# Attention A's step in new slots: the router's units, the weighing and the sends moved in a hand-written order

## The chip, the cores and the metric

The program runs on one core of a Trainium2 chip. The metric is the device time of one execution in microseconds; the median of three runs is compared. The engines are TensorE (PE; PEld is its weight load), VectorE (DVE), ScalarE (ACT), GpSimd (POOL) and SyncE (SP), which only issues transfers. Each engine takes its own instructions strictly in order and waits on semaphores. An instruction that waits holds up all that stand behind it on its engine.

## The reference, cut to what matters

```python
x = L0_attn_a_x                                    # 8 batches of 256 tokens, 256 wide
x = x + attn_a(layernorm(x), Wq, Wk, Wv, Wo)       # 32 heads of 8, 8 key heads, rope, causal softmax
x = x + ffn(layernorm(x), ...)                     # mixture of experts, below
x = x + attn_b(layernorm(x), ...)
x = x + ffn(layernorm(x), ...)

def ffn(h):
    n = rmsnorm(h, norm_w)
    scores = softmax(n @ gate_w.T); w, ids = top_k(scores, 4)     # 32 experts
    # each expert takes up to C = 2*T*4/32 tokens, in order; the rest are dropped
    return h + routed(n, w, ids, w13, w2) + (silu(n @ shared_gate_w) * (n @ shared_up_w)) @ shared_down_w
```

The changed part is Attention A, together with the front of the first mixture of experts (its "router": layer norm, RMS norm, logits, top 4, slot numbers, and the sending of rows to the experts' slots), which is woven into it.

## The kernel before, in words

`attention_a` is one software pipeline. Its outer loop runs over steps t from -3 to 11, its inner one over 24 slots v (`UNITS`). Every engine walks the same steps and slots, each in its own order written out by hand, and semaphores tie them together. In step t, slot v:

- TensorE issues one score product of batch t-1 (`scores`, L949: one of 8 key heads, one of 3 causal blocks), one product for the row maxima of batch t (`maxima`, L979 and L981), in every fourth slot the weighing of four units with the values (`weigh`, L962, called a burst here; `burst_at` says when), and the named work of the slot (`SLOTS_OF`): X (turn the normed rows), Q0 and Q1 (queries, keys, values), T0 and T1 (turn the split parts), M0 and M1 (turn the row maxima), H00 to H11 (turn the weighed values), C and O (turn the context, output product), Rt, G and P (router: turn the rows, logits, positions). `BEHIND` says which batch a name works on.
- ScalarE takes the exponential of the slot's scores (L1125), copies what TensorE's named work of the slot before left in PSUM, and has units in fixed slots: `move` (L1118: a burst's sums out of PSUM, for H), `make_h` and `squares` for the router, `high` and `mid` (bf16 parts).
- GpSimd masks the exponentials of the 16 units of 24 on the diagonal (L912), takes reciprocal roots (`root`, `layer_root`, `rms_root`), computes the third bf16 part (`low`), and sends the router's rows by indirect transfers (`router.send`, L415, slots in `SENDS`, counted from the batch's own step).
- VectorE reduces the row maxima (`largest`, L1228, of the slot before), does its share of the named work, and the router's units: `statistics`, `scale` (L514, L515), `choose`, `mark`, `count`, `run_on`, `locate` (L400, L401), `slots` (L408 to L410).
- SyncE stores the turned parts to DRAM, and loads keys, queries and row maxima back in the layout of the products (`load_keys`, `load_queries`, `load_maxima`).

The ties that the prediction uses, each on a semaphore:

```python
wait(pe, smax_read, b * UNITS + n - 1)                    # maxima n waits for the reduce of n - 2 (L976)
pe.wait_ge(max_loaded[half][b % 2], 16 * (b // 2 + 1))    # scores 0 and 12 wait for max_t (L948)
dve.wait_ge(self.rrms_ready, b + 1)                       # scale waits for rms_root
read(sp, ("T1", t + 1)); sp.dma_start(scratch...)         # the store waits for ScalarE's copy of T1
sp.wait_ge(stored, 16 * (t + 2)); load_keys(t + 1); load_queries(t + 1, 0); load_maxima(t, 0)
pool.wait_ge(p_ready, (t - 1) * UNITS + v + 1)            # a mask waits for its exponential
```

In GpSimd's loop a slot's mask stands first, then roots, then sends. In TensorE's loop a slot's named work stands ahead of `OPENS` and `DOWNS`, the products of the shared expert of the first mixture, which fill the last steps (9 and 10), with `TANHS` on ScalarE and `ACTIVATES` and `ADDS` on VectorE. Behind step 11 follow the last route, the last shared expert and the experts' stage. In the trace, transfers into the query tile are named `g_w<-a_max_t` (maxima) and `g_w<-a_scratch` (queries), those into the keys `a_k_t<-a_scratch`.

Of the kernel before, what the change touches and what calls it, by code (L numbers as in the profile page):

```python
# [693 lines left out]
def attention_a(nc, g, dram):  # L694
# [20 lines left out]
    SLOTS_OF = {1: "M1", 2: "Rt", 3: "H11", 4: "G", 7: "C", 8: "H00", 9: "X", 10: "O", 11: "Q0", 12: "T1", 13: "M0",  # L715
# [3 lines left out]
    SENDS = (19, 21, 23, 25, 27, 29, 31, 33)  # L719

    MOVES = {2: (1, 1), 6: (0, 0), 14: (0, 1), 18: (1, 0)}
    FIRST, LAST = -3, B + 4
    OPENS = {(B + 1, 11): 0, (B + 1, 12): 1, (B + 1, 16): 2, (B + 1, 19): 3, (B + 2, 5): 4, (B + 2, 15): 5, (B + 2, 20): 6}
    DOWNS = {(B + 1, 17): 0, (B + 1, 18): 1, (B + 1, 20): 2, (B + 2, 4): 3, (B + 2, 18): 4}
    TANHS = {(B + 1, 12): 0, (B + 1, 13): 1, (B + 1, 22): 2, (B + 2, 0): 3, (B + 2, 9): 4, (B + 2, 20): 5, (B + 2, 21): 6}
    ACTIVATES = {(B + 1, 16): 0, (B + 1, 17): 1, (B + 1, 22): 2, (B + 2, 2): 3, (B + 2, 13): 4, (B + 2, 20): 5}
    ADDS = {(B + 1, 18): 0, (B + 1, 20): 1, (B + 2, 3): 2, (B + 2, 14): 3}
# [36 lines left out]
    def burst_at(t, v):  # L764

        if v % 4 != 1:
            return None
        b, k = (t - 1, (v - 5) // 4) if v >= 5 else (t - 2, 5)
        return (b, k) if 0 <= b < B else None

    with ExitStack() as ctx:
# [116 lines left out]
        def _(pool):  # L888
# [19 lines left out]
            def step(t):  # L908
                for v in range(UNITS):
# [14 lines left out]
                    if v == 16 and 0 <= t - 2 < B:  # L924
                        router.layer_root(pool, t - 2)
                    if v == 22 and 0 <= t - 2 < B:
                        router.rms_root(pool, t - 2)
# [141 lines left out]
        def _(act):  # L1069
# [50 lines left out]
            def step(t):  # L1120
                for v in range(UNITS):
# [8 lines left out]
                    if v in MOVES:  # L1130
                        half, c = MOVES[v]
                        b = t - 2 if v == 2 else t - 1
# [12 lines left out]
                    if 0 <= t - 2 < B:  # L1145
                        if v in (17, 19):
                            router.make_h(act, t - 2, (v - 17) // 2)
                        if v in (20, 21):
                            router.squares(act, t - 2, v - 20)
# [19 lines left out]
        def _(dve):  # L1169
# [76 lines left out]
            def step(t):  # L1246
                for v in range(UNITS):
# [6 lines left out]
                    if v in (5, 16) and 0 <= t + 3 < B:  # L1254
                        statistics(t + 3, v // 16)
                    if v == 17 and t == FIRST:
# [10 lines left out]
                    if 0 <= t - 2 < B:  # L1267
                        if v == 14:
                            read(dve, ("O", t - 2))
                        if v in (14, 15):  # L1270
                            router.statistics(dve, t - 2, v - 14)
                    if 0 <= t - 3 < B:
                        if v in (0, 1):
                            if v == 0 and t == 3:
# [1041 lines left out]
```

## Time and profile before

| | |
|---|---|
| median of 3 runs | 1259.82 us (1258.49 to 1260.53) |
| the profiled execution | 1251.87 us, its span 1250.1 us |
| granted clock of TensorE, mean | 0.941 of full speed |
| busy, share of the span | TensorE 87%, VectorE 69%, ScalarE 53%, GpSimd 55% |
| Attention A | from 0 to about 379 us of the span |
| first score of steps 1 to 8 | 60.9, 99.8, 135.8, 170.1, 205.0, 241.1, 274.2, 304.9 us |

Busy time counts an engine's own instructions, not its waits. The profile names, for an idle stretch, what released the engine at its end. Steps 9 to 11 hold no scores.

### The profile page before, as it was taken

Reading aid. Unit: us, or ns where it says so; the run is one execution under the profiler, and the core shown is the slowest. Engines: PE = TensorE matmul, PEld = TensorE weight load, DVE = VectorE, ACT = ScalarE, POOL = GpSimd, SP = SyncE. Lnnn points to the kernel's source line nnn. Section 1 sums busy time; section 2 is a strip of 40 time slices with the busy share of each in tenths; the row PEclk is TensorE's granted clock in tenths of the full one; section 3 lists DMA queues with packets and bytes.
Section 4 is the critical chain, followed back from the end, with each engine's and each line's share of the span. In section 5 each row is a group of like instructions: output and inputs, shape, how many; then the busy total and the mean of one; then the engine's idle time right before and its main releaser. Section 6 shows DMA issues by size and latency. Waiting matters only on the chain. (4 is left out here: it accounts for less than half of the span.)

```text
span 1250.1 us, 25343 instructions
## 1 busy us (share of the span) xinstructions
PE 1093.5 (87%) x6940; PEld 811.5 (65%) x6940; DVE 867.9 (69%) x2944; ACT 666.3 (53%) x1855; POOL 693.8 (55%) x830
## 2 busy tenths in 40 slices
PE   4797998989877999967999999999999936999978
PEld 2344554544466899954677777777767725899955
DVE  3765788767465877755867878788676546777758
ACT  2255677656522344433778677786777722344421
POOL 3133467666754666633565777786664754566630
PEclk7788999989988999987999999999999967999989
DMA  4476865453267666630010123131200133655554
GB/s 128 104 222 201 253 201 154 131 159 115 93 229 231 181 192 183 184 117 22 14 35 22 63 91 107 52 109 50 99 27 19 44 128 116 194 161 154 143 179 173
DMA packets 125019, 158.72 MB, mean 127 GB/s; under 512 B 17624, under 2 KB 107482, under 8 KB 123729
## 3 DMA queue, kind: packets, MB, share of 16 engines
q1 hardware_dynamic: 79952, 92.83, 24.9%
q0 software_dynamic: 18784, 37.90, 9.3%
q10 hardware_dynamic: 26144, 26.38, 6.7%
q8 instruction: 59, 0.97, 0.3%
q14 instruction: 80, 0.65, 0.2%
HBM read 80.58 MB, written 90.97 MB: 137 GB/s over the span
## 5 line engine op out<-in xcount | busy, mean ns | idle before, releaser
L1969 PE MATMUL f_experts_ps_g<-f_experts_rows_t,f_experts_stage 128*128 128x128 f32 x1536 | 206.6, 279 | 0.0
L1521 POOL TENSOR_SCALAR g_w<-g_w,b_share 128x256 f32<-128x256 f32 x128 | 132.2, 1033 | 111.5 <-DVE b_share L1804 108.5
L1969 PEld LDWEIGHTS f_experts_ps_g<-f_experts_rows_t,f_experts_stage 128*128 128x128 f32 x1536 | 190.3, 195 | 0.2
L1662 ACT ACTIVATE g_w<-b_ps_s,b_peak 128x256 f32<-128x256 f32 x256 | 119.0, 470 | 84.2 <-DVE b_peak L1811 83.6
L1228 DVE TENSOR_REDUCE a_row_max<-a_ps_m 128x2 bf16<-128x512 f32 (+1 forms) x192 | 128.9, 684 | 47.2 <-PE a_ps_m L981 45.8
L1125 ACT ACTIVATE a_probs<-a_ps_s 128x512 f32<-128x512 f32 x192 | 113.7, 599 | 84.3 <-PE a_ps_s L949 83.2
L912 POOL TENSOR_SCALAR_AFFINE_SELECT a_probs<-a_probs 128x512 f32<-128x512 f32 x128 | 82.7, 653 | 101.1 <-ACT a_probs L1125 100.9
L2015 POOL DMA_INDIRECT chosen<-f_experts_res,f_experts_target x96 | 97.0, 1011 | 70.4 <-issue 49.0
L1561 PE MATMUL b_ps_s<-b_k_t,b_weights_q_t 128*128 128x256 f32 x512 | 132.2, 380 | 0.0
L2015 POOL DMA_INDIRECT early<-f_experts_res,f_experts_target x96 | 96.2, 1002 | 62.6 <-issue 46.6
L1811 DVE TENSOR_REDUCE b_peak<-b_ps_s 128x2 f32<-128x512 f32 x128 | 88.0, 688 | 56.9 <-PE b_ps_s L1561 56.3
L1995 ACT COPY f_experts_rows_t<-f_experts_ps_t 128x256 f32<-128x256 f32 x192 | 71.5, 372 | 91.0 <-PE f_experts_ps_t L1960 89.7
L1561 PEld LDWEIGHTS b_ps_s<-b_k_t,b_weights_q_t 128*128 128x128 f32 x512 | 94.2, 190 | 38.9 <-issue 24.1
L1977 PE MATMUL f_experts_ps_o<-g_w,f_experts_act_t 128*128 x384 | 117.9, 389 | 1.7 <-DVE f_experts_act_t L2040 1.7
L2000 ACT ACTIVATE f_experts_silu<-f_experts_ps_g 128x128 f32<-128x128 f32 x192 | 53.2, 277 | 104.5 <-PE f_experts_ps_g L1969 104.0
L2040 DVE TENSOR_TENSOR f_experts_act_t<-f_experts_silu,f_experts_ps_g 128x128 f32<-128x128 f32 x192 | 55.1, 287 | 70.4 <-ACT f_experts_silu L2000 69.9
L2034 DVE COPY f_experts_stage<-g_w 128x512 f32 x192 | 88.2, 460 | 21.6 <-issue 11.2
L979 PE MATMUL a_ps_m<-a_k_t,g_w 72*128 72x128 bf16 (+1 forms) x512 | 79.9, 261 | 20.5 <-DVE a_row_max L1228 13.9
L1960 PE MATMUL f_experts_ps_t<-g_consts,f_experts_rows 128*128 128x128 f32 x384 | 75.5, 279 | 22.0 <-DMA f_experts_rows<-slots_in 20.7
L949 PE MATMUL a_ps_s<-g_w,a_k_t 73*128 73x512 bf16 x192 | 76.2, 399 | 12.8 <-DMA g_w<-a_max_t 9.8
L979 PEld LDWEIGHTS a_ps_m<-a_k_t,g_w 72*128 72x128 bf16 x512 | 43.9, 103 | 62.0 <-DVE a_row_max L1228 29.3
L1960 PEld LDWEIGHTS f_experts_ps_t<-g_consts,f_experts_rows 128*128 128x128 f32 x384 | 53.1, 144 | 45.9 <-DMA f_experts_rows<-slots_in 23.4
(328 smaller groups left out, 2532.6 us busy)
## 6 DMA issues: line engine op xcount, KB each, us to landing
slots_in<-a_zeros ACTq DMA_DIRECT2D x16, 1056.0 KB, 6.3
f_experts_rows<-slots_in SPq DMA_DIRECT2D x96, 132.0 KB, 2.3
f_experts_rows<-slots_in SPq DMA_DIRECT2D x96, 130.0 KB, 2.7
results<-f_experts_res SPq DMA_DIRECT2D x96, 128.0 KB
g_w<-a_scratch SPq DMA_DIRECT2D x48, 192.0 KB
g_w<-in_w ACTq DMA_DIRECT2D x4, 2048.0 KB, 11.0
chosen<-b_zeros SPq DMA_DIRECT2D x8, 1024.0 KB, 5.8
store_got<-chosen SPq DMA_DIRECT2D x8, 1024.0 KB, 10.8
```

The source lines that it names most:

```text
L979: nc.tensor.matmul(bank[:, r], q_t[0:KROWS, b % 2, first + r, c * P:(c + 1) * P], k_t[0:KROWS, b % K_RING, group, 0:(c + 1) * P], start=(r ...
L1125: nc.scalar.activation(probs[:, v % PROBS].rearrange("p r t -> p (r t)"), ps_s[:, v % 2], ACT.Exp, scale=float(DA) ** -0.5).then_inc(p_rea ...
L1228: nc.vector.tensor_reduce(row_max[:, c, first:first + reps], ps_m[:, n % 2].rearrange("p (r s) -> p r s", s=(c + 1) * P), AX.X, ALU.max).t ...
L1521: nc.gpsimd.tensor_scalar(probs[:, n % PROBS, 0], probs[:, n % PROBS, 0], share[:, n % SMALL, 0:1], None, ALU.mult).then_inc(p_scaled, 1)
L1561: last = nc.tensor.matmul(ps_s[:, n % 2, c * T:(c + 1) * T], q_t[:, h, c], k_t[:, b % 2].rearrange("p c s -> p (c s)"), start=True, stop=True)
L1662: last = nc.scalar.activation(probs[:, n % PROBS, c], ps_s[:, n % 2, c * T:(c + 1) * T], ACT.Exp, bias=peak[:, n % SMALL, c:c + 1], accum_ ...
L1811: nc.vector.tensor_reduce(peak[:, n % SMALL], ps_s[:, n % 2].rearrange("p (c s) -> p c s", c=2), AX.X, ALU.max, negate=True).then_inc(peak ...
L1960: last = nc.tensor.transpose(ps_t[:, j % 2, k * P:(k + 1) * P], rows[:, j % RING, k * P:(k + 1) * P], ident)
L1969: last = nc.tensor.matmul(ps_g[:, j % 2, half * P:(half + 1) * P], stage[:, j % STAGES, k, half * INNER:(half + 1) * INNER], rows_t[:, j % ...
L1977: nc.tensor.matmul(ps_o[:, j % 2, 0:D], act_t[:, j % DEEP], g.w2[:, bass.ds(owner_of(j), 1), :].rearrange("p o f -> p (o f)"), start=True, ...
L2015: nc.gpsimd.indirect_dma_start(out=into, out_offset=bass.IndirectOffsetOnAxis(ap=target[:, j % RING], axis=0), in_=res[:, j % RING], in_of ...
L2034: nc.vector.tensor_copy(stage[:, j % STAGES].rearrange("p k f -> p (k f)"), g.w13[:, bass.ds(owner, 1)].rearrange("p o k f -> p (o k f)")) ...
```

## The change

Only slot numbers change, no instruction. On TensorE the bursts go one slot later (slots 2, 6, 10, ... for 1, 5, 9, ...), Rt, H11 and G too. On ScalarE the `move`s follow by one slot, `make_h` goes from 17 and 19 to 19 and 20, `squares` from 20 and 21 to 21 and 22. On GpSimd `layer_root` goes from 16 to 17, `rms_root` from 22 to slot 0 of the next step, and the eight sends of a batch from 19, 21, 23, 1, ..., 9 to 23, 1, ..., 13. On VectorE the statistics of the coming batch go from 16 to 18, the router's second statistics from 15 to 16, `scale` from 0 and 1 to 1 and 2, `count` from 11 to 10, `run_on` from 12 to 11, `locate` from 16 to 19, `slots` from 17 to 22. The tables of the shared expert's work in steps 9 and 10 are set anew.

```diff
--- before.py
+++ after.py
@@ -712,19 +712,19 @@
     K_RING, V_RING = 3, 4
 
 
-    SLOTS_OF = {1: "M1", 2: "Rt", 3: "H11", 4: "G", 7: "C", 8: "H00", 9: "X", 10: "O", 11: "Q0", 12: "T1", 13: "M0",
+    SLOTS_OF = {1: "M1", 3: "Rt", 4: "H11", 5: "G", 7: "C", 8: "H00", 9: "X", 10: "O", 11: "Q0", 12: "T1", 13: "M0",
                 14: "P", 16: "H01", 19: "Q1", 21: "T0", 22: "H10"}
     BEHIND = {"M1": 1, "Rt": 3, "H11": 2, "G": 3, "C": 2, "H00": 1, "X": -2, "O": 2, "Q0": -2, "T1": -1, "M0": 0,
               "P": 3, "H01": 1, "Q1": -2, "T0": -2, "H10": 1}
-    SENDS = (19, 21, 23, 25, 27, 29, 31, 33)
-
-    MOVES = {2: (1, 1), 6: (0, 0), 14: (0, 1), 18: (1, 0)}
+    SENDS = (23, 25, 27, 29, 31, 33, 35, 37)
+
+    MOVES = {3: (1, 1), 7: (0, 0), 15: (0, 1), 19: (1, 0)}
     FIRST, LAST = -3, B + 4
-    OPENS = {(B + 1, 11): 0, (B + 1, 12): 1, (B + 1, 16): 2, (B + 1, 19): 3, (B + 2, 5): 4, (B + 2, 15): 5, (B + 2, 20): 6}
-    DOWNS = {(B + 1, 17): 0, (B + 1, 18): 1, (B + 1, 20): 2, (B + 2, 4): 3, (B + 2, 18): 4}
-    TANHS = {(B + 1, 12): 0, (B + 1, 13): 1, (B + 1, 22): 2, (B + 2, 0): 3, (B + 2, 9): 4, (B + 2, 20): 5, (B + 2, 21): 6}
-    ACTIVATES = {(B + 1, 16): 0, (B + 1, 17): 1, (B + 1, 22): 2, (B + 2, 2): 3, (B + 2, 13): 4, (B + 2, 20): 5}
-    ADDS = {(B + 1, 18): 0, (B + 1, 20): 1, (B + 2, 3): 2, (B + 2, 14): 3}
+    OPENS = {(B + 1, 11): 0, (B + 1, 12): 1, (B + 1, 19): 2, (B + 1, 22): 3, (B + 2, 6): 4, (B + 2, 15): 5, (B + 2, 20): 6}
+    DOWNS = {(B + 1, 20): 0, (B + 1, 21): 1, (B + 1, 23): 2, (B + 2, 4): 3, (B + 2, 18): 4}
+    TANHS = {(B + 1, 12): 0, (B + 1, 13): 1, (B + 1, 23): 2, (B + 2, 1): 3, (B + 2, 9): 4, (B + 2, 20): 5, (B + 2, 21): 6}
+    ACTIVATES = {(B + 1, 19): 0, (B + 1, 20): 1, (B + 1, 23): 2, (B + 2, 3): 3, (B + 2, 13): 4, (B + 2, 22): 5}
+    ADDS = {(B + 1, 21): 0, (B + 1, 22): 1, (B + 2, 4): 2, (B + 2, 14): 3}
 
     def slots_of(t):
 
@@ -763,9 +763,9 @@
 
     def burst_at(t, v):
 
-        if v % 4 != 1:
+        if v % 4 != 2:
             return None
-        b, k = (t - 1, (v - 5) // 4) if v >= 5 else (t - 2, 5)
+        b, k = (t - 1, (v - 6) // 4) if v >= 6 else (t - 2, 5)
         return (b, k) if 0 <= b < B else None
 
     with ExitStack() as ctx:
@@ -921,10 +921,10 @@
                             pool.wait_ge(root_ready, 1)
                             nc.gpsimd.memset(k_t[64:KROWS + 1].rearrange("p s g t -> p (s g t)"), -1.0).then_inc(keys_made, 1)
                             pool.wait_ge(keys_made, 1)
-                    if v == 16 and 0 <= t - 2 < B:
+                    if v == 17 and 0 <= t - 2 < B:
                         router.layer_root(pool, t - 2)
-                    if v == 22 and 0 <= t - 2 < B:
-                        router.rms_root(pool, t - 2)
+                    if v == 0 and 0 <= t - 3 < B:
+                        router.rms_root(pool, t - 3)
                     for b, n in sends_at(t, v):
                         if (b, n) == (0, 0):
                             pool.wait_ge(g.cleared, 16 * CLEARS)
@@ -1129,7 +1129,7 @@
                         work(name, b)
                     if v in MOVES:
                         half, c = MOVES[v]
-                        b = t - 2 if v == 2 else t - 1
+                        b = t - 2 if v == 3 else t - 1
                         if 0 <= b < B:
                             move(b, half, c)
                     if v in (0, 1) and 0 <= t + 2 < B:
@@ -1143,10 +1143,10 @@
                     if v == 1 and 0 <= t + 1 < B:
                         mid(t + 1, 1)
                     if 0 <= t - 2 < B:
-                        if v in (17, 19):
-                            router.make_h(act, t - 2, (v - 17) // 2)
-                        if v in (20, 21):
-                            router.squares(act, t - 2, v - 20)
+                        if v in (19, 20):
+                            router.make_h(act, t - 2, v - 19)
+                        if v in (21, 22):
+                            router.squares(act, t - 2, v - 21)
                     if 0 <= t - 3 < B:
                         if v in (4, 9):
                             router.grow_x(act, t - 3, v // 9)
@@ -1251,9 +1251,9 @@
                     name, b = work_at(earlier, n)
                     if name:
                         work(name, b)
-                    if v in (5, 16) and 0 <= t + 3 < B:
-                        statistics(t + 3, v // 16)
-                    if v == 17 and t == FIRST:
+                    if v in (5, 18) and 0 <= t + 3 < B:
+                        statistics(t + 3, v // 18)
+                    if v == 19 and t == FIRST:
                         begin()
                     if 0 <= t + 2 < B:
                         if v == 13:
@@ -1267,26 +1267,26 @@
                     if 0 <= t - 2 < B:
                         if v == 14:
                             read(dve, ("O", t - 2))
-                        if v in (14, 15):
-                            router.statistics(dve, t - 2, v - 14)
+                        if v in (14, 16):
+                            router.statistics(dve, t - 2, (v - 14) // 2)
                     if 0 <= t - 3 < B:
-                        if v in (0, 1):
-                            if v == 0 and t == 3:
+                        if v in (1, 2):
+                            if v == 1 and t == 3:
                                 dve.wait_ge(g.gates_loaded, 16 * 5)
-                            router.scale(dve, t - 3, v)
+                            router.scale(dve, t - 3, v - 1)
                         if v in (6, 7):
                             read(dve, ("G", t - 3))
                             router.choose(dve, t - 3, v - 6)
                         if v == 9:
                             router.mark(dve, t - 3)
+                        if v == 10:
+                            router.count(dve, t - 3)
                         if v == 11:
-                            router.count(dve, t - 3)
-                        if v == 12:
                             router.run_on(dve, t - 3)
-                        if v == 16:
+                        if v == 19:
                             read(dve, ("P", t - 3))
                             router.locate(dve, t - 3)
-                        if v == 17:
+                        if v == 22:
                             router.slots(dve, t - 3)
                     if (t, v) in ACTIVATES:
                         shared.activate(dve, ACTIVATES[t, v])
```

## Rows read from the trace of the kernel before

**Rows 1.** Busy time by step: window, engine busy (instructions) each, clock, DMA share, GB/s.

```profile
99.80:135.80 36.00, 33.62 (x221) 17.91 (x221) 22.84 (x52) 22.15 (x45) 14.00 (x27) 0.87 0.68 212
135.80:170.10 34.30, 32.03 (x236) 18.28 (x237) 28.47 (x72) 24.44 (x54) 15.84 (x29) 1.00 0.76 232
170.10:205.00 34.90, 31.98 (x237) 18.43 (x237) 29.15 (x72) 24.25 (x54) 25.17 (x39) 1.00 0.54 161
205.00:241.10 36.10, 33.88 (x239) 18.89 (x236) 27.94 (x69) 24.61 (x54) 23.90 (x35) 0.95 0.53 152
241.10:274.20 33.10, 28.72 (x219) 15.99 (x216) 25.94 (x62) 22.13 (x49) 24.45 (x37) 0.98 0.60 178
274.20:304.90 30.70, 29.52 (x208) 16.20 (x209) 22.04 (x52) 19.40 (x44) 17.39 (x27) 0.91 0.37 119
```

**Rows 2.** Waits between 99 and 305 us: us in total, times, longest.

```profile
PE a_ps_m L979 <- DVE a_row_max L1228: 9.8, 11, 2.0
PE a_ps_s L949 <- DMA g_w<-a_max_t: 9.8, 4, 5.8
```

**Rows 3.** Timeline of step 4: start, us, engine, line, tiles [idle before <- releaser].

```profile
194.82 0.39 PE L979 MATMUL a_ps_m<-a_k_t,g_w 72*128 72x256 bf16 x2 [1.17 <-DVE a_row_max L1228]
...
199.06 0.39 PE L979 MATMUL a_ps_m<-a_k_t,g_w 72*128 72x256 bf16 x2 [1.37 <-DVE a_row_max L1228]
```

**Rows 4.** Timeline of the opening of step 3, all engines.

```profile
135.75 0.22 POOL L348 TENSOR_SCALAR a_r_meps<-a_r_ssq 128x2 f32<-128x2 f32 x1
135.76 0.38 PE L949 MATMUL a_ps_s<-g_w,a_k_t 73*128 73x512 bf16 x1 [0.23 <-DMA g_w<-a_max_t]
136.05 0.71 POOL L350 TENSOR_TENSOR a_r_rrms<-a_r_meps,g_minus_half 128x2 f32<-128x2 f32 x1
...
137.16 0.80 DVE L515 SCALAR_TENSOR_TENSOR a_r_xin<-a_r_xin,a_r_rrms,g_norm_w 128x256 f32<-128x256 f32 x1
...
137.88 0.68 DVE L1228 TENSOR_REDUCE a_row_max<-a_ps_m 128x4 bf16<-128x512 f32 x1
...
138.72 0.39 PE L949 MATMUL a_ps_s<-g_w,a_k_t 73*128 73x512 bf16 x1
...
139.37 0.66 PE L540 MATMUL a_ps_w<-g_consts,a_r_xin 128*128 128x128 f32 x4
...
139.81 0.64 POOL L912 TENSOR_SCALAR_AFFINE_SELECT a_probs<-a_probs 128x512 f32<-128x512 f32 x1 [0.77 <-ACT a_probs L1125]
```

**Rows 5.** SP queue and landings (KB, us to land) in steps 3 and 4.

```profile
156.18 0.38 SPq L866 DMA_DIRECT2D a_scratch<-a_parts_t  x1
...
164.66 0.51 SPq L849 DMA_DIRECT2D g_w<-a_max_t  x1
...
g_w<-a_max_t SPq DMA_DIRECT2D x1, 8.0 KB, 5.3
...
198.04 0.51 SPq L849 DMA_DIRECT2D g_w<-a_max_t  x1
...
g_w<-a_max_t SPq DMA_DIRECT2D x1, 8.0 KB, 4.7
```

**Rows 6.** Timeline of the opening of step 7, TensorE.

```profile
274.17 0.58 PE L949 MATMUL a_ps_s<-g_w,a_k_t 73*128 73x512 bf16 x1 [3.53 <-DMA g_w<-a_max_t]
```

**Rows 7.** Timeline of the opening of step 5, TensorE and GpSimd.

```profile
207.19 0.72 POOL L350 TENSOR_TENSOR a_r_rrms<-a_r_meps,g_minus_half 128x2 f32<-128x2 f32 x1
...
208.56 0.62 PE L962 MATMUL a_ps_u<-a_probs,a_values 128*32 128x512 f32 x1 [0.80 <-POOL a_probs L912]
...
208.69 1.07 POOL L415 DMA_INDIRECT slots_in<-a_r_xin,a_r_slot_in  x1 [0.18 <-issue]
```

**Rows 8.** Timeline near the end of Attention A, TensorE and VectorE.

```profile
354.57 1.13 PE L614 MATMUL a_ps_u<-g_w_down,a_x_t 128*128 128x256 f32 x4
...
355.80 0.42 DVE L608 SCALAR_TENSOR_TENSOR a_x_t<-a_xn,a_ps_s 128x256 f32<-128x256 f32 x1
...
356.82 1.08 PE L546 MATMUL a_ps_w<-g_w_gates,a_r_xin_t 128*128 128x32 f32 x8 [0.67 <-ACT a_r_xin_t L562]
```

## The prediction

> **What bounds the kernel now.** The page comes first: one core, one long program, a span of 1250.1 us. The profiled execution took 1251.87 us in all, 8 us (0.6%) under the median of the timed runs, 1259.82, which agree within 2 us. The sum below is made of differences inside the profiled execution and is then laid on the median. The edit touches Attention A alone, the first 380 us, and adds no instruction, so only moved waits count. About 0.2% (2.5 us) is what can be told from no change.
>
> Second, the busy time by step [rows 1]. The windows are steps 2 to 7 of the loop, cut where TensorE issues the first score of each. In steps 2 to 5 TensorE is busy for 31.98 to 33.88 us of 34.3 to 36.1, VectorE for 22.84 to 29.15, ScalarE and GpSimd for less. TensorE sets the pace inside a step, and VectorE is close behind.
>
> Third, who made TensorE wait [rows 2]. Between 99 and 305 us it stood 9.8 us, in 11 waits, for the row maxima that VectorE reduces, and as long, in 4 waits, for `max_t`, the transfer that brings the maxima of a step's first half into the query tile. The first sum is what the edit can win. In step 4 it is 1.17 us ahead of slot 17's maxima and 1.37 us ahead of slot 19's [rows 3].
>
> Fourth, what the opening of a step hangs on. Step 3 opens with 0.23 us of waiting for `max_t` [rows 4]: step 2 was ended by a transfer, not by TensorE. The SP queue shows the chain [rows 5]. In step 3 the store of the turned parts is issued at 156.18, right behind ScalarE's copy of T1 (slot 12). Keys, queries and `max_t` follow; `max_t` is issued at 164.66 and takes 5.3 us to land, at 170.0, and step 4 opens at 170.1. From T1's copy to the landing this is 13.8 us, and nothing that VectorE does in slots 13 to 23 is part of it. Time won there in steps 2 and 3 only becomes a longer wait for `max_t`. Time lost in slots 0 to 12 comes ahead of the chain and lengthens the step in full. In step 4 `max_t` was issued at 198.04 and landed at 202.7, 2.3 us before step 5 opened at 205.0: there is slack. Step 7 opens after 3.53 us of waiting for it [rows 6].
>
> **The change, part by part.**
>
> *VectorE, slots 13 to 23.* The router's second statistics go behind the reduce that slot 17's maxima need, the input statistics from 16 to 18, `locate` from 16 to 19, `slots` from 17 to 22. But all stay in the same half of the step; only `count` and `run_on` come a slot earlier. VectorE's total there is nearly the same, and later units now stand ahead of the reduces of slots 19 and 22. I bound the gain of a step by nothing and by its two waits, 2.5 us [rows 3], and take 0.8, nearer to nothing, since the same work must pass between the same reduces. ScalarE's `move` for H01 now comes one slot before H01, not two, which takes some of it back.
>
> *GpSimd and VectorE, slots 0 to 3.* Here is the cost. `rms_root` leaves slot 22 for slot 0, and in the queue it stands behind slot 0's mask, which waits for slot 0's exponential. With S the step's first score: from a score to its mask it was 1.09 (138.72 to 139.81), the mask took 0.64, so S + 1.73; `rms_root` took 1.01 (135.75 to 136.76), so S + 2.8 [rows 4]. Before, it had run while step 3 was opening, and was over at S + 1.0. `scale` in VectorE's slot 1 waits for it, and behind `scale` stands the reduce of slot 1, for which the maxima of slot 3 wait. One `scale` and one reduce, 0.72 + 0.68 by rows 4, with their waits: maxima 3 at S + 4.3, where TensorE would come to them at S + 3.4. The second `scale` then holds Rt until about S + 5.05. Before, Rt began at 139.37, S + 3.61, with the same burst and M1 done and one bare slot (0.55) less; its equal would be S + 4.16. So +0.9 in a step without sends. I let it range from 0.3 to 1.2: less if neither engine slows the other, more if both are slowed.
>
> From step 5 on, the send of slot 23 (1.07) also stands ahead of slot 0's mask. In step 5 `rms_root` ended at 207.91, S + 2.9 [rows 7]; the new order (mask 23, send, mask 0, `rms_root`) ends it near S + 4.6. Against that the burst, now in slot 2, no longer waits for unit 23's mask, a wait of 0.80 [rows 7]. Net +1.0 in step 5; up to 2.1 where the old burst had waited little.
>
> *The bursts one slot later* cost TensorE nothing in themselves: slots 0 to 12 hold three as before. `G` in slot 5 makes `choose` wait about 1 us in VectorE's slot 6; the burst in TensorE's slot 6 covers it, and without that cover it would show in slot 8.
>
> *Sends.* Eight a step before and after. They leave slots 19 and 21, where masks and the second norm are due, and land in 11 and 13, where GpSimd has room. Fewer fall beside the transfer chain; but `max_t` took 5.3 us in step 3 with no send about and 4.7 in step 4 with some [rows 5], so I give nothing for it.
>
> *The end.* Two things move on the chain that ends Attention A. `slots` of batch 6 now stands between two adds: some 0.3. And `down` 3 (slot 4 of step 10) stands ahead of the last `G` (slot 5). It waits for a product that ended at 356.22; `G` went at 356.82. A `down`, or a pair of them that overlaps, takes 1.13 [rows 8], so `G` goes near 357.8: +1.0. The choice, the route and the last shared expert all hang on `G`. I take +1.2 together.
>
> **The sum**, by step. Steps 1 and 2: 0 (no `scale` yet, and transfers set their ends). Step 3: +0.9, since a transfer sets its end too. Step 4: TensorE's way is 34.9 + 0.9 - 0.8 = 35.0, the transfers' 202.7 - 170.1 + 0.9 = 33.5; so +0.1. Step 5: +1.0 - 0.8, and 0.1 for H01: +0.3. Step 6: its end lies under 3.53 us of waiting, so its second half wins nothing: +1.5, midway from 0.9 to 2.1. Step 7: its opening is covered by that wait, and no transfer binds its end: -1.0, about one mean wait (9.8 / 11). Step 8, scores alone: `rms_root` and a send ahead of Rt, and H00 and H01 one slot closer to their moves: +1.2, as the opening of step 5 and a little more. End: +1.2. Together 0.9 + 0.1 + 0.3 + 1.5 - 1.0 + 1.2 + 1.2 = +4.2 us, 1264.0.
>
> **A rule weighed.** The granted clock is 1.00 in steps 3 and 4, and 0.87 and 0.91 in steps 2 and 7 [rows 1], of which step 7 opens with a long wait; its first score lasts 0.58 us where step 3's lasts 0.38 [rows 4, 6], so it ran at the lower level, 1.2 GHz. The edit moves idle time from mid-step to the opening. By the Trainium skill, "TensorE: Matmul & The Clock Gate", Part 1, the slow clock is the default and activity releases it; the trace agrees (0.58 beside 0.38). By that rule gathered waits may cost more than scattered ones, and the result would be the third rival's; by the rows alone an opening with 0.23 us of waiting runs at full clock.
>
> **Rivals.** *The chain gives way (faster).* If `max_t` lands 1 to 2 us sooner because fewer sends share the queues, the waits for reduces count. For it: step 4 has 2.3 us of slack behind the landing. Against it: the landings of rows 5. Price: 9.8 us won [rows 2], less about 4 for the openings, 1254. It decides once T1's copy to landing falls below 12 us in steps 3 and 6.
>
> *It evens out (same).* `scale` costs the low 0.3, step 6 loses only 0.9, and steps 4 and 5 win 0.5 more each: 4.2 - 0.6 - 0.6 - 1.0 and as much in steps 5 and 8 leave about +1, 1261.
>
> *Half clock at the openings (slower still).* If steps 3, 4 and 6 open at the lower level for about 3.5 us, each loses about 1.7 ahead of the chain: 1269.
>
> **How the numbers follow.** Forecast 0.48, half clock 0.10, even 0.25, the chain 0.17. The forecast's own range is 1262.3 to 1267. The range goes down through the even case to 1256, and up to 1269.5 for most of the clock case. Slower by over 0.2%: 0.58; within it: 0.25; faster: 0.17.
>
> **What would show it.** Right: `scale` waits for `rms_root` in slot 1 of steps 3 to 6; slot 3's maxima wait for a reduce; TensorE waits longer for `max_t` at the openings of steps 3, 4 and 7, while its waits for reduces in slots 16 to 19 shrink; the last `G` lies behind a `down`. Wrong: `max_t` landing sooner after T1's copy, or steps 3 to 6 shorter than before.

## The result, and the profile after

The changed kernel takes 1274.3 us (median of 4 runs, 1272.8 to 1277.5) beside 1259.15 us (4 runs) of the kernel before: a ratio of 1.0131, with a 95% interval of 1.0113 to 1.0149. It is slower, as forecast, but by 15 us instead of 4, and outside the stated range (1256 to 1269.5). The profiled execution took 1274.47 us in all, with a span of 1271.8 us, 21.7 us more than the span of before. Attention A now ends at 398.4 us instead of 379.4, so 19 of those 21.7 us lie in it; behind it the program takes 873.4 us where it took 870.7. The medians differ by 15.2 us, less than these two profiles, so the sizes by step below are those of one execution each.

The busy time by step, windows cut at the first score of each step, steps 1 to 8 and the end of Attention A. The columns are the window, its length, each engine's busy time (instructions), the granted clock, DMA share and GB/s; [rows 1] are the rows of before for steps 2 to 7:

```profile
59.90:100.02 40.12, 31.10 (x199) 15.32 (x196) 23.26 (x49) 20.62 (x38) 13.38 (x22) 0.84 0.72 212
100.02:137.16 37.14, 35.35 (x220) 17.88 (x221) 22.83 (x52) 22.58 (x45) 13.96 (x26) 0.85 0.66 206
137.16:172.19 35.03, 32.36 (x237) 18.07 (x237) 28.12 (x73) 24.82 (x55) 16.10 (x30) 1.00 0.74 226
172.19:206.46 34.27, 32.10 (x236) 18.15 (x237) 27.11 (x72) 23.70 (x53) 24.23 (x37) 1.00 0.54 160
206.46:250.16 43.70, 40.33 (x238) 22.20 (x237) 27.87 (x69) 24.75 (x54) 22.53 (x34) 0.80 0.43 126
250.16:283.21 33.05, 29.09 (x218) 15.70 (x216) 24.88 (x59) 21.54 (x48) 22.16 (x34) 1.00 0.58 168
283.21:313.85 30.64, 29.63 (x208) 16.04 (x209) 22.69 (x55) 19.47 (x44) 19.91 (x30) 0.94 0.44 130
313.85:346.57 32.72, 26.63 (x122) 11.55 (x121) 9.57 (x33) 19.38 (x43) 20.41 (x31) 0.79 0.12 41
346.57:398.41 51.84, 39.27 (x159) 29.55 (x158) 28.05 (x103) 11.17 (x33) 28.52 (x35) 0.84 0.55 183
```

The same view of the kernel before for the three windows that [rows 1] leave out (step 1, step 8, end):

```profile
60.93:99.81 38.88, 29.46 (x199) 14.91 (x196) 23.11 (x49) 19.91 (x38) 13.37 (x22) 0.90 0.74 217
304.93:330.94 26.01, 21.48 (x121) 8.95 (x119) 9.92 (x34) 18.61 (x43) 19.94 (x31) 1.00 0.15 52
330.94:379.42 48.48, 37.16 (x158) 27.23 (x158) 28.64 (x103) 11.69 (x33) 27.58 (x35) 0.89 0.57 193
```

Two steps carry the loss. Step 5 grew by 7.6 us (36.1 to 43.7) and step 8 by 6.7 (26.0 to 32.7); the end grew by 3.4, steps 1 and 2 by 1.2 each, step 3 by 0.7; step 4 lost 0.6, and steps 6 and 7 are as they were. In both long steps the count of TensorE's instructions is the same to within one and its busy time is 5.2 to 6.5 us more. The column of the clock says why: 0.80 and 0.79 where it was 0.95 and 1.00.

The same view of the changed kernel, steps 5 and 8 cut where the clock changes:

```profile
206.46:213.60 7.14, 5.14 (x38) 2.28 (x37) 4.93 (x11) 4.92 (x11) 6.24 (x10) 1.00 0.69 166
213.60:227.30 13.70, 13.70 (x62) 8.97 (x61) 7.03 (x19) 6.29 (x14) 5.74 (x8) 0.50 0.53 180
...
313.85:319.40 5.55, 2.69 (x16) 0.54 (x13) 2.20 (x6) 3.46 (x7) 4.47 (x7) 1.00 0.08 25
319.40:333.10 13.70, 13.65 (x50) 7.12 (x51) 2.84 (x12) 6.67 (x15) 7.58 (x10) 0.50 0.19 68
```

For 13.7 us TensorE runs at 0.50, the lower level of 1.2 GHz, and has work all that time. At full clock that work is some 6.85 us (an estimate, half of 13.7, if no other engine held it up). Step 5 has a second, short stretch at half clock, from 240.9 to 244.3, like the one that the kernel before has in this step (231.7 to 235.1); the long one is new. Ahead of each long stretch stands one long wait. The timeline of step 5, TensorE, then VectorE, then GpSimd:

```profile
210.06 0.39 PE L949 MATMUL a_ps_s<-g_w,a_k_t 73*128 73x512 bf16 x1
212.26 0.40 PE L979 MATMUL a_ps_m<-a_k_t,g_w 72*128 72x128 bf16 x4 [1.81 <-DVE a_row_max L1228]
...
210.76 0.15 DVE L514 TENSOR_SCALAR a_r_xin<-g_consts 128x1 f32<-128x1 f32 x1 [2.19 <-POOL a_r_rrms L350]
210.83 0.77 DVE L515 SCALAR_TENSOR_TENSOR a_r_xin<-a_r_xin,a_r_rrms,g_norm_w 128x256 f32<-128x256 f32 x1
211.53 0.68 DVE L1228 TENSOR_REDUCE a_row_max<-a_ps_m 128x2 bf16<-128x512 f32 x1
...
206.99 0.63 POOL L912 TENSOR_SCALAR_AFFINE_SELECT a_probs<-a_probs 128x512 f32<-128x512 f32 x1 [0.34 <-ACT a_probs L1125]
207.80 1.14 POOL L415 DMA_INDIRECT slots_in<-a_r_xin,a_r_slot_in  x1 [0.17 <-issue]
208.96 0.65 POOL L912 TENSOR_SCALAR_AFFINE_SELECT a_probs<-a_probs 128x512 f32<-128x512 f32 x1
...
210.00 0.72 POOL L350 TENSOR_TENSOR a_r_rrms<-a_r_meps,g_minus_half 128x2 f32<-128x2 f32 x1
```

Read upwards from TensorE: the maxima of slot 3 wait 1.81 us for VectorE's reduce, the reduce stands behind `scale`, `scale` waits 2.19 us for `rms_root`, and `rms_root` stands in GpSimd's queue behind mask 23, a send and mask 0. It ends at 210.72, S + 4.3 with S = 206.46, the step's first score. In step 8 `Rt` itself waits:

```profile
316.32 0.39 PE L949 MATMUL a_ps_s<-g_w,a_k_t 73*128 73x512 bf16 x1
319.45 1.11 PE L540 MATMUL a_ps_w<-g_consts,a_r_xin 128*128 128x128 f32 x4 [2.74 <-DVE a_r_xin L515]
```

TensorE's waits from 100.02 to 313.85 us (in total, times, longest), beside [rows 2]:

```profile
PE a_ps_m L979 <- DVE a_row_max L1228: 10.5, 15, 1.8
PE a_ps_s L949 <- DMA g_w<-a_max_t: 7.8, 4, 5.8
```

By the sum of its waits the changed kernel is hardly worse than the one before: 10.5 beside 9.8 us, and 7.8 beside 9.8. Half of the waiting for reduces now lies in slot 3 (0.70, 0.79, 1.81 and 1.82 us in steps 3 to 6), where there was none over 0.35 us, and that in slots 16 to 19 has shrunk. The time went to the clock. From the windows above and [rows 1], length times (1 - clock), summed over the nine windows, is 37.7 us now and 19.1 before: 18.6 us more, and the nine windows together are 20.0 us longer.

### The profile page after: what moved, and what is told of

The parts are those of the page before. It is cut to its first block and busy times, and to the rows that moved or that the text cites. A ratio compares the mean times of both kernels' runs of the same rounds, so it can differ in the third digit from the quotient of the medians.

```text
span 1271.8 us, 25343 instructions
## 1 busy us (share of the span) xinstructions
PE 1115.3 (88%) x6940; PEld 820.4 (65%) x6940; DVE 865.2 (68%) x2944; ACT 667.8 (53%) x1855; POOL 693.5 (55%) x830
## 5 line engine op out<-in xcount | busy, mean ns | idle before, releaser
L1228 DVE TENSOR_REDUCE a_row_max<-a_ps_m 128x2 bf16<-128x512 f32 (+1 forms) x192 | 129.3, 683 | 37.7 <-PE a_ps_m L981 36.2
L979 PE MATMUL a_ps_m<-a_k_t,g_w 72*128 72x128 bf16 (+1 forms) x512 | 82.1, 267 | 20.2 <-DVE a_row_max L1228 13.4
L949 PE MATMUL a_ps_s<-g_w,a_k_t 73*128 73x512 bf16 x192 | 79.3, 418 | 10.8 <-DMA g_w<-a_max_t 7.8
L979 PEld LDWEIGHTS a_ps_m<-a_k_t,g_w 72*128 72x128 bf16 x512 | 44.5, 105 | 62.9 <-DVE a_row_max L1228 29.2
```

The source lines that it names most:

```text
L979: nc.tensor.matmul(bank[:, r], q_t[0:KROWS, b % 2, first + r, c * P:(c + 1) * P], k_t[0:KROWS, b % K_RING, group, 0:(c + 1) * P], start=(r ...
L1228: nc.vector.tensor_reduce(row_max[:, c, first:first + reps], ps_m[:, n % 2].rearrange("p (r s) -> p r s", s=(c + 1) * P), AX.X, ALU.max).t ...
```

## The experiments

Twelve kernels, measured in groups of four on three chips, each group beside 29 to 35 runs of the kernel before on the same chip (medians 1259.43, 1258.28 and 1259.97). The last column, the profiled span times its mean clock, is roughly what the schedule would take if it never left the full clock.

| kernel | median us (runs) | ratio to before, 95% | span | clock | span x clock |
|---|---|---|---|---|---|
| before | 1259.15 (4) | | 1250.1 | 0.941 | 1176 |
| after | 1274.3 (4) | 1.0131 [1.0113, 1.0149] | 1271.8 | 0.922 | 1173 |
| after_root23 | 1253.7 (12) | 0.9976 [0.9949, 1.0002] | 1248.4 | 0.942 | 1176 |
| before_root0 | 1290.7 (6) | 1.0249 [1.0212, 1.0287] | 1288.8 | 0.914 | 1178 |
| before_late | 1267.47 (12) | 1.0062 [1.0034, 1.0090] | 1269.2 | 0.934 | 1185 |
| after_send25 | 1261.92 (12) | 1.0014 [0.9984, 1.0044] | 1271.3 | 0.926 | 1177 |
| after_late58 | 1264.91 (12) | 1.0039 [1.0011, 1.0067] | 1265.9 | 0.929 | 1176 |
| after_late34 | 1254.59 (12) | 0.9968 [0.9945, 0.9992] | 1253.5 | 0.937 | 1175 |
| after_root0_first | 1262.71 (12) | 1.0042 [1.0019, 1.0065] | 1259.9 | 0.931 | 1173 |
| before_early_root22 | 1266.5 (12) | 1.0049 [1.0020, 1.0078] | 1268.0 | 0.930 | 1179 |
| root23_clears | 1248.43 (8) | 0.9925 [0.9893, 0.9957] | 1247.7 | 0.939 | 1172 |
| before_clears | 1255.27 (12) | 0.9958 [0.9930, 0.9985] | 1256.9 | 0.933 | 1173 |
| root23_oldsends | 1264.67 (12) | 1.0041 [1.0018, 1.0065] | 1268.6 | 0.929 | 1179 |
| root23_oldtables | 1250.07 (12) | 0.9938 [0.9907, 0.9968] | 1248.4 | 0.939 | 1172 |

The spans reach over 41 us, the products over 14, and over 8 without before_late. A kernel's own twelve executions lie 9 to 18 us apart, and the longer ones mostly show the lower clock. A single profile can therefore be far from its median (that of after_send25 is the longest of its 12 runs, that of the kernel before, 1251.87 us, is shorter than any of its timed runs), and medians carry the verdicts below. The difference between two kernels' medians is itself uncertain by some 5 us.

The clock of every run was taken too, not of the profiled ones alone. The time lost to the clock, span times (1 - clock), has over all runs of a kernel a mean of 79 us in after_root23, 96 in the changed kernel (4 runs), 87 in after_late58, 106 in before_root0 and 81 to 83 in the kernel before. In before_late and root23_oldsends it is 81 too: what those two lose isn't lost to the clock.

### Is it the late root?

**after_root23**: `rms_root` alone is put back, into slot 23 of the step before.

```diff
-                    if v == 0 and 0 <= t - 3 < B:
-                        router.rms_root(pool, t - 3)
+                    if v == 23 and 0 <= t - 2 < B:
+                        router.rms_root(pool, t - 2)
```

> The changed kernel with one unit put back: rms_root in GpSimd's slot 23 of the step before (behind the squares, which stay where the change put them), in place of slot 0. Theory (late root): in the changed kernel TensorE waits 0.70, 0.79, 1.81 and 1.82 us ahead of slot 3's maxima in steps 3 to 6 and 2.74 us ahead of Rt in step 8, since scale waits for rms_root; the granted clock falls to half for 13.65 us right behind the waits of steps 5 and 8, about 6.8 us each. With the root early all of these waits are under 0.4 us, both long stretches at half clock are gone, and the median is 1257 to 1261, as the kernel before. Rival (the other moves, the units of the second half, the sends or the tables, or a clock that falls for reasons of its own): the median stays at 1270 or more, though the waits in slot 3 are gone.

Measured: 1253.7 us, 20.6 below the changed kernel and below what was expected. GpSimd in step 5, whose first score is at 208.74, and TensorE ahead of slot 3's maxima:

```profile
209.27 0.64 POOL L912 TENSOR_SCALAR_AFFINE_SELECT a_probs<-a_probs 128x512 f32<-128x512 f32 x1 [0.33 <-ACT a_probs L1125]
...
210.41 0.71 POOL L350 TENSOR_TENSOR a_r_rrms<-a_r_meps,g_minus_half 128x2 f32<-128x2 f32 x1
...
212.34 0.39 PE L949 MATMUL a_ps_s<-g_w,a_k_t 73*128 73x512 bf16 x1
212.56 0.39 PE L979 MATMUL a_ps_m<-a_k_t,g_w 72*128 72x128 bf16 x4
```

The root ends at S + 2.4 instead of S + 4.3 and no wait is left there. Its windows for steps 5 and 8:

```profile
208.74:242.88 34.14, 32.34 (x239) 18.09 (x236) 27.95 (x69) 24.35 (x54) 22.84 (x34) 1.00 0.55 161
303.28:329.18 25.90, 20.55 (x122) 8.65 (x121) 10.15 (x33) 19.17 (x43) 20.56 (x31) 1.00 0.15 52
```

Both stretches are gone: 34.14 and 25.90 us at a clock of 1.00. `Rt` in step 8 still waits 0.9 us, more than the 0.4 expected. One unit in one queue costs the changed kernel its whole loss, and everything else in the change, taken with it, is a small gain that the interval (0.9949 to 1.0002) just fails to make certain.

**before_root0 and before_early_root22** are the same pair on the other side. Both are the kernel before with the units of the first half one slot later (`scale` in 1 and 2; `Rt`, `H11`, `G` in 3, 4, 5; bursts, moves), and they differ in `rms_root` alone:

```diff
-        if v % 4 != 1:
+        if v % 4 != 2:
...
-                            router.scale(dve, t - 3, v)
+                            router.scale(dve, t - 3, v - 1)
...
-                    if v == 22 and 0 <= t - 2 < B:
-                        router.rms_root(pool, t - 2)
+                    if v == 0 and 0 <= t - 3 < B:
+                        router.rms_root(pool, t - 3)
```

(The last four lines are in before_root0 only.)

> The kernel before with the first-half part of the change alone: rms_root in GpSimd's slot 0, scale in VectorE's slots 1 and 2, Rt, H11 and G in slots 3, 4 and 5, the weighing bursts and ScalarE's moves one slot later. VectorE's units of the second half, the sends and the tables of the end are as before. Theory (late root): waits of 0.7 to 1.8 us ahead of slot 3's maxima, a long stretch at half clock in at least one of steps 5 and 8, and a median of 1266 to 1276. Rival (the second half, the sends or the tables cost it): 1257 to 1262.

> The kernel before with scale, Rt, H11, G, the bursts and the moves one slot later, as in before_root0 (1290.7 us), but rms_root where it was, in slot 22. The two differ in rms_root alone. Theory: no wait over 0.5 us ahead of slot 3's maxima, and 1253 to 1262, some 30 us below before_root0. Rival (the burst and the weighing one slot later cost it): 1275 or more.

Measured: 1290.7 and 1266.5 us. The late root costs 24 us in this pair, and more than I had expected in before_root0. Its step 5 has a wait of 2.48 us in slot 3:

```profile
219.08 0.40 PE L979 MATMUL a_ps_m<-a_k_t,g_w 72*128 72x128 bf16 x4 [2.48 <-DVE a_row_max L1228]
...
212.21:259.39 47.18, 41.85 (x238) 22.79 (x236) 28.46 (x69) 24.71 (x54) 24.01 (x35) 0.78 0.39 116
```

That is 47.18 us at 0.78, beside 37.75 at 0.95 in before_early_root22, which has no such wait. before_early_root22 itself missed its range (1253 to 1262) by 4 us: the first half alone, with an early root, still costs 8 us. Its steps 3 and 4 each keep two late waits, 1.21 us in slot 17 and 1.32 in slot 18, akin to those that [rows 3] show for step 4. About 6 of the 8 us go with the clock (87 us lost to it in the mean of its 12 runs, 81 in the kernel before), but what in this order makes it fall more often isn't settled.

### The wait, or the clock behind it?

**after_late58 and after_late34** are after_root23 with `rms_root` left in slot 0 in two steps only, by batch: 2 and 5 (steps 5 and 8), or 0 and 1 (steps 3 and 4). The edit of the first, against the changed kernel:

```diff
-                    if v == 0 and 0 <= t - 3 < B:
+                    if v == 0 and t - 3 in (2, 5):
                         router.rms_root(pool, t - 3)
+                    if v == 23 and 0 <= t - 2 < B and t - 2 not in (2, 5):
+                        router.rms_root(pool, t - 2)
```

> The changed kernel with rms_root in slot 23 of the step before (after_root23, 1253.7 us), but left in slot 0 in steps 5 and 8, the two in which the changed kernel's clock fell for 13.65 us. Clock theory: both waits (1.8 and 2.7 us) come back and the clock falls to half behind each; 6.8 us for each stretch and 3.7 us of waits, so 1264 to 1272. Rival (the waits alone cost it, and the clock fell for other reasons): 1256 to 1259.

> The same with rms_root in slot 0 in steps 3 and 4 alone, where the changed kernel waited 0.70 and 0.79 us and its clock stayed at full. Clock theory: no stretch at half clock beyond those of after_root23 in steps 3 and 4; the two waits cost at most 1.5 us: 1253 to 1256. Rival (any late root costs some us a step, by the clock or by a later transfer): 1259 or more.

Measured: 1264.91 and 1254.59 us, 11.2 and 0.9 above after_root23. In late58 the waits come back as 1.82 and 2.73 us, and the clock is at half from 213.0 us, inside the first, and from 315.4, behind the second (this kernel has two lines more, so L979 and L1228 are L981 and L1230 here):

```profile
213.39 0.61 PE L981 MATMUL a_ps_m<-a_k_t,g_w 72*128 72x128 bf16 x4 [1.82 <-DVE a_row_max L1230]
...
213.00:223.20 10.20, 9.81 (x44) 6.01 (x45) 5.50 (x16) 2.87 (x6) 5.63 (x7) 0.50 0.88 284
315.40:329.10 13.70, 13.70 (x50) 7.17 (x51) 2.85 (x12) 6.67 (x15) 7.48 (x10) 0.50 0.19 68
```

Waits of 3.7 us more (1.82 in step 5, and 2.73 where after_root23 has 0.9) cost 11.2 us by the medians and 9.2 by the means; the rival that counts waits alone had said 1256 to 1259. The windows of steps 5 and 8 are 41.75 and 32.75 us, 7.6 and 6.9 more than in after_root23, so this profile shows both falls (step 5 again with the short stretch, 240.3 to 243.7, beside the long one). Over the 12 runs of each, 7.8 us more are lost to the clock than in after_root23, so it isn't the profile alone that says so. The 12 executions reach from 1255.9 us at a clock of 0.936 to 1269.9 at 0.928: the clock doesn't fall to the same extent in each. In late34 the two waits of 0.7 us in steps 3 and 4 leave the clock at 1.00 there:

```profile
140.27:175.18 34.91, 32.52 (x239) 17.96 (x236) 28.04 (x74) 24.69 (x54) 16.01 (x30) 1.00 0.73 225
175.18:209.45 34.27, 32.21 (x237) 18.13 (x238) 27.43 (x72) 24.06 (x54) 24.48 (x37) 1.00 0.54 160
...
304.13:333.98 29.85, 25.01 (x123) 10.60 (x123) 9.84 (x34) 19.28 (x43) 20.65 (x31) 0.83 0.13 45
```

Its third line is a caution. Step 8 is the same schedule as in after_root23, with the same 0.89 us of waiting ahead of `Rt`, and yet this profile shows 0.83 and 29.85 us where that one shows 1.00 and 25.90. In step 8 the clock falls in one execution and holds in another, with the same waits. after_late34 also gives the price of a short wait: 0.66 and 0.69 us in slot 3, no fall, and a median within 1 us of after_root23's.

### Where it stands in the queue

**after_root0_first** keeps `rms_root` in slot 0 and puts it ahead of slot 0's mask (its two lines now stand above the mask's). **after_send25** takes the send out of slot 23:

```diff
-    SENDS = (23, 25, 27, 29, 31, 33, 35, 37)
+    SENDS = (25, 27, 29, 31, 33, 35, 37, 39)
```

> The changed kernel with rms_root in GpSimd's slot 0 of the same step as in the change, but ahead of slot 0's mask in the queue, not behind it. Theory (it is late because it stands behind the mask, which waits for slot 0's exponential): it is over about 1.0 us behind the first score where no send stands ahead of it, and some 2 us behind it where one does; the waits ahead of slot 3's maxima are under 0.5 us in steps 3 and 4 and under 1.2 in 5 and 6; 1253 to 1260. Rival (the slot itself is too late): 1268 or more.

> The changed kernel with the eight sends a step in slots 1, 3, ... 15 of the step after, so that no send stands in slot 23 ahead of slot 0's mask and rms_root. Theory (late root): the wait ahead of slot 3's maxima in steps 5 and 6 falls from 1.8 to about 0.8 us, as in steps 3 and 4, and the half clock of step 5 is gone (6.8 us); in step 8 the wait falls from 2.74 to about 1.7 us, and its half clock may stay. Median 1262 to 1269. Rival (the clock does not follow these waits): 1272 to 1276.

Measured: 1262.71 and 1261.92 us, 11.6 and 12.4 below the changed kernel. The first misses its range by 2.7 us, the second lies 0.1 us under the lower edge of its own. With the root ahead of mask 0, it ends at S + 1.7 in step 3 and slot 3 has no wait; in step 5, still behind a send, at S + 3.6, and 1.1 us are left; step 5 takes 35.04 us at a clock of 1.00. Without the send, in after_send25:

```profile
218.80 0.40 PE L979 MATMUL a_ps_m<-a_k_t,g_w 72*128 72x128 bf16 x4 [0.66 <-DVE a_row_max L1228]
```

In step 5 the wait is 0.66 us instead of 1.81, and the step runs at full clock, 34.66 us. Each of the two things that the root stands behind, mask and send, is worth over half of the loss (11.6 and 12.4 of 20.6 us): either one less brings the wait of step 5 down to where the clock holds. In both kernels step 8 keeps its wait (2.4 and 1.4 us) and, in the profile, about 10 us at half clock (in after_root0_first in two pieces).

### The other parts of the change

**before_late** is the kernel before with the second half of the change alone: `layer_root`, `make_h`, `squares`, the statistics, `locate`, `slots`, `count` and `run_on` in their new slots, and `rms_root` in 23. **root23_oldsends** is after_root23 with the sends back in 19, 21, 23, 1, ... 9. **root23_oldtables** is after_root23 with the five tables of the shared expert as before.

> The kernel before with the second-half part of the change alone: layer_root, make_h, squares, the statistics, locate, slots, count and run_on in the changed kernel's slots, rms_root in GpSimd's slot 23, right behind the squares. Scale, Rt, G, the bursts, the sends and the tables are as before. Theory: waits for reduces in slots 16 to 19 shrink by some 0.8 us a step, but the transfers set the openings of steps 3, 4 and 7, so that the median is 1256 to 1260. Rival (the waits count in full): 1250 to 1254. Rival (this half costs the time): 1268 or more.

> after_root23 with the sends back in slots 19, 21, 23, 1, ... 9. If moving the sends is worth nothing: 1252 to 1256. If it carries the gain of after_root23 over the kernel before: 1258 or more, with rms_root late behind the sends of slots 21 and 23 and scale waiting over 0.5 us in steps 5 to 8.

> after_root23 with the five tables of the shared expert (OPENS, DOWNS, TANHS, ACTIVATES, ADDS) as before the change. The prediction's term for the end, +1.2 us for down 3 ahead of the last G and slots ahead of an add, would show here as a gain: 1252.5, with Attention A's end, from its last score on, 1.2 us shorter than after_root23's 48.0. If the last G hangs on scale and not on down 3, the end is 48.0 again and the median 1252 to 1256.

Measured: 1267.47, 1264.67 and 1250.07 us. before_late lies above its range (1256 to 1260) and just under the one of the rival that this half costs the time; root23_oldsends fell where the sends were to carry the gain. The two have one cause in common, which their expectations lacked. A send needs its slot numbers, and `slots` moved from VectorE's slot 17 to 22, while both kernels still issue a send in slot 19. GpSimd in root23_oldsends, step 5 (first score at 209.41), and VectorE's wait there; the same wait in before_late:

```profile
209.04 1.09 POOL L415 DMA_INDIRECT slots_in<-a_r_xin,a_r_slot_in  x1 [6.90 <-DVE a_r_slot_in L410]
...
213.39 1.09 POOL L415 DMA_INDIRECT slots_in<-a_r_xin,a_r_slot_in  x1 [0.18 <-issue]
...
215.82 0.22 POOL L348 TENSOR_SCALAR a_r_meps<-a_r_ssq 128x2 f32<-128x2 f32 x1
...
DVE a_r_xin L514 <- POOL a_r_rrms L350: 5.1, 1, 5.1
```

```profile
DVE a_r_xin L514 <- POOL a_r_rrms L350: 5.7, 1, 5.7
```

The send blocks GpSimd for 6.90 us, the layer's root, the masks and `rms_root` come late behind it, and `scale` waits 5.1 and 5.7 us. So the move of the sends is worth 11 us once `slots` has moved: the one is the condition of the other. This loss is one of waiting: both kernels lose no more to the clock than the kernel before. In before_late the transfers add to it, with 17.8 us of waiting for `max_t` in steps 2 to 7 where [rows 2] have 9.8.

The kernel with the old tables is within the spread of after_root23 (1250.07 beside 1253.7 us; their runs reach from 1247 to 1264 and from 1249 to 1262). In its profile the end of Attention A is 45.4 us, 2.6 less, but with 6.8 us of half clock where after_root23 has 10.2. The experiment did not test what its expectation named, since `down` 3 is in slot 4 of both tables.

### The chain of transfers

**root23_clears and before_clears** move the 17 clears of the slots table, 1 MB each, from slots 3, 7, ... 23 of steps 1 to 3 to slots 0, 2, ... 10, so that none is issued in the second half of a step:

```diff
-                n = (t - 1) * 6 + v // 4
-                if n == 0 and v % 4 == 3:
+                n = (t - 1) * 6 + v // 2
+                if n == 0 and v == 0:
                     act.wait_ge(zeros_made, 1)
-                if 1 <= t <= 3 and v % 4 == 3 and n < CLEARS:
+                if 1 <= t <= 3 and v in (0, 2, 4, 6, 8, 10) and n < CLEARS:
```

> after_root23 (1253.7 us) with the 17 clears of the slots table (1 MB each) issued by ScalarE in slots 0, 2, ... 10 of steps 1 to 3, not in slots 3, 7, ... 23, so that none is issued beside the chain from T1's store to the landing of max_t. Theory (the clears slow that chain): max_t of the first half lands some 2 to 3 us sooner after T1's store, TensorE's 5.96 us of waiting ahead of step 2 shrinks to 3 or less, and 1247 to 1252. Rival (the chain is bound by its own transfers): 1252 to 1256. Rival (six clears in a row delay the second half's max_t or the loads of the first slots): 1258 or more.

> The kernel before with the same move of the clears. Theory: its 5.84 us of waiting ahead of step 2 shrinks by 2 to 3 us: 1251 to 1257, so that after_root23's gain and this one add up. Rival: no change, 1257 to 1261.

Measured: 1248.43 and 1255.27 us, 5.3 and 4.7 below the kernels without this edit, as expected (after_root23 was measured on another chip; on its own chip before_clears is at 0.9930 to 0.9985 of the kernel before). The opening of step 2 in after_root23, then in root23_clears:

```profile
103.63 0.59 PE L949 MATMUL a_ps_s<-g_w,a_k_t 73*128 73x512 bf16 x1 [5.96 <-DMA g_w<-a_max_t]
...
slots_in<-a_zeros ACTq DMA_DIRECT2D x3, 1056.0 KB, 6.7
...
g_w<-a_max_t SPq DMA_DIRECT2D x1, 8.0 KB, 7.9
```

```profile
98.00 0.38 PE L949 MATMUL a_ps_s<-g_w,a_k_t 73*128 73x512 bf16 x1 [1.74 <-DMA g_w<-a_max_t]
...
g_w<-a_max_t SPq DMA_DIRECT2D x1, 8.0 KB, 4.1
```

Three clears were issued around `max_t`, 8 KB that took 7.9 us to land; with none it takes 4.1. The wait falls from 5.96 to 1.74 us, and the first score behind it lasts 0.38 us, not 0.59. root23_clears has the lowest median of this study, 0.9925 of the one before (0.9893 to 0.9957). Its interval overlaps that of root23_oldtables, and with both edits no kernel was run.

## Why the prediction was wrong

**The mechanism of the wait was right.** `scale` waits for `rms_root`, the reduce for `scale`, and slot 3's maxima for the reduce. I had the root over at S + 2.8 in step 3 and S + 4.6 in step 5; it was over at S + 2.8 and S + 4.3. For step 3 I had +0.9, and the step took 0.7 more. GpSimd's queue was read rightly, with its mask and its send.

**The step that failed is the price of a wait on TensorE.** In the sum, step 5 got +0.3 and step 8 +1.2: a wait of 1 to 2 us was worth 1 to 2 us, less what it displaced. They measured +7.6 and +6.7. Windows of equal work in after_late58 and after_root23 put the price of the waits of 1.82 and 2.73 us at 7.6 and 6.9 us, since each is followed by 10 to 14 us at the lower clock. The clock had no term in the sum at all; it stood only in a rival.

**The half-clock rival had the right kind of cause in the wrong place.** I gave it 0.10, set it at the openings of steps 3, 4 and 6, and priced a stretch at 1.7 us. Steps 3, 4 and 6 ran at 1.00 throughout. The falls came in slot 3 of steps 5 and 8, behind a stall that the prediction had itself worked out, and each cost some 6.85 us. By the Trainium skill, "TensorE: Matmul & The Clock Gate", Part 1, the slow clock is the default and activity releases it; the trace agrees as to idleness before the fall, but TensorE was then busy for 13.70 of 13.70 us and the clock stayed at 0.50 all that time. The prediction named no row for its stretches of 3.5 us; the nearest are steps 5 and 6 of [rows 1] (a clock of 0.95 and 0.98, so about 3.6 and 1.3 us at half). The two new ones are four times as long. The kernel before also has one twice as long as the 3.5, 6.8 us (272.7 to 279.5) that begin inside its wait of 3.53 us ahead of step 7. No run shows what makes a stretch long or short.

**Steps 3 to 7 without the clock.** Step 4 shows the gain that I had taken at 0.8 and bounded by 2.5: its waits in slots 17 and 18 are 0.68 and 0.40, beside 1.17 and 1.37 in slots 17 and 19 [rows 3]. That is 1.5 us won, while 0.79 are lost in slot 3, and the step is 0.6 shorter (forecast +0.1). Step 6 was forecast at +1.5 and is unchanged, though it does wait 1.82 us in slot 3: the chain of transfers at its end took 2 us less (below). Step 7 was forecast at -1.0 and is unchanged too; its opening waits 1.24 us for `max_t`, not 3.53 [rows 6].

**The chain of transfers** set the openings of steps 3, 4 and 7, as the prediction had it (0.18, 0.59 and 1.24 us of waiting there). The waits there were to grow; only step 4's did (from 0.16), so that sign failed. In step 3 the chain is as it was: 13.9 us from the issue of T1's store to the opening, before and after. In step 6 it isn't. Issue of the store and of the first keys, before, then after:

```profile
260.11 0.38 SPq L866 DMA_DIRECT2D a_scratch<-a_parts_t  x1
265.13 2.99 SPq L844 DMA_DIRECT2D a_k_t<-a_scratch  x9
```

```profile
271.10 0.38 SPq L866 DMA_DIRECT2D a_scratch<-a_parts_t  x1
274.49 2.98 SPq L844 DMA_DIRECT2D a_k_t<-a_scratch  x9
```

The keys followed the store after 5.0 us and now after 3.4, and from the store to the opening of step 7 it was 14.1 us and is 12.1 (12.0 in after_root23). So the rival by which the chain gives way, whose test was under 12 us in steps 3 and 6, failed in step 3 and came near in step 6, and what it gave there hid the late root's 1.8 us. Which of the moved units shortened it wasn't tested. The two kernels with the clears moved confirm that the chain binds at step 2.

**The end** was forecast at +1.2 and is +3.4. `down` 3 ahead of the last `G` is worth less than my 1.0: from `Rt` to `G` it is 1.70 us in after_root23 (352.96 to 354.66) and 1.28 before (355.54 to 356.82), so 0.4. The late root, which I had left out here, shows again: the `Rt` of batch 6 waits 2.35 us for `scale` (1.14 in after_root23), and from 353.6 to 360.4 the clock is at half, a stretch that after_root23 and the kernel before don't have in this place. In all, the end has 17 us at half clock where the kernel before has 10.2, which at half the time lost is 3.4 us, about the whole of the difference. after_root23, whose root is early, does the same end in 47.96 us, 0.5 less than the kernel before.

```profile
351.36 0.66 PE L540 MATMUL a_ps_w<-g_consts,a_r_xin 128*128 128x128 f32 x4 [2.35 <-DVE a_r_xin L515]
```

**What stays open.** Step 6 of the changed kernel waits as long as step 5 (1.82 beside 1.81 us), and its clock holds. Slot 3 of step 5 waited 1.8 us or more in three profiles (after, after_late58, before_root0), and all three have a long stretch at half clock behind it; where it waited 1.1 us or less, none has. That is an observation on one place in 14 profiles, not a threshold: before_root0 waited 1.70 us in step 6 and has 10.2 us at half clock there, and executions of one kernel differ. The kernel before has a wait of 2.04 us in step 2 with only 3.4 us at half clock behind it. What ties the length of a stretch to the wait ahead of it is open.

## What to carry to other kernels

A single wait of 2 to 3 us on TensorE can cost two to three times itself (3.7 us of waiting cost 9 to 11 in after_late58), while waits of 0.7 us cost next to nothing (after_late34). When a schedule is rearranged, look for the longest single wait that it makes as well as for the sum of the waits: here the sum hardly changed, and one unit in GpSimd's queue was worth 20.6 us.

Write down what a unit stands behind in its own queue and what it needs from another. `rms_root` behind a mask and a send, and a send behind a `slots` that had moved past it, each cost about 11 us or more, and each was mended by a new place for one kind of unit. The losses differ in kind, the first by the clock, the second by waiting. Large transfers that nobody waits for belong where no small one is on the path: 1 MB clears had doubled the landing of 8 KB.

## What was not expected of the hardware

The lower clock outlasts its cause by far: 13.7 us at 0.50 in which TensorE was busy for 13.70 and 13.65 us, behind waits of 1.81 and 2.74 us. It is also not the same in each execution of a program: the 12 of after_late58 have mean clocks from 0.925 to 0.936 and times from 1255.9 to 1269.9 us.
